# A four-layer graph network: two node tiles side by side in the f32 transposes and products of the node phases

**Profile.** The page is one execution under the profiler, slowest core; times in us unless marked ns, Lnnn a source line. Parts: engine busy times, 40 slices in busy tenths (PEclk is TensorE's granted clock), DMA queues, the critical chain, the costliest instruction groups (busy, mean ns, idle before and its releaser), DMA issues. The chain is left out here.

```text
span 9217.4 us, 249498 instructions
## 1 busy us (share of the span) xinstructions
PE 7101.9 (77%) x84292; PEld 6261.9 (68%) x84292; DVE 6545.3 (71%) x18880; ACT 3179.6 (34%) x6051; POOL 4540.8 (49%) x3929
## 2 busy tenths in 40 slices
PE   6577566666666999999977999799975666666666
PEld 6344566666666888898876888688864555555555
DVE  3899444444435999999986888488864777777775
ACT  1000111111123666666654666366631111111111
POOL 1788777777710000000003666166633777777774
PEclk9676788888857999999997999699975665555665
DMA  5412333333303323322322334133422222222221
GB/s 62 58 42 43 95 100 103 100 101 102 100 21 93 93 93 92 93 93 93 92 70 80 102 102 102 54 101 102 103 61 38 51 49 51 50 50 51 51 51 41
DMA packets 718460, 697.33 MB, mean 76 GB/s; under 512 B 394630, under 2 KB 523494, under 8 KB 717864
## 3 DMA queue, kind: packets, MB, share of 16 engines
q1 hardware_dynamic: 590488, 539.53, 21.5%
q0 software_dynamic: 125776, 150.49, 8.7%
q10 hardware_dynamic: 1728, 0.25, 0.0%
HBM read 639.21 MB, written 50.66 MB: 75 GB/s over the span
## 5 line engine op out<-in xcount | busy, mean ns | idle before, releaser
L805 POOL DMA_INDIRECT soft_G<-soft,soft_idx x1568 | 1599.2, 1020 | 540.7 <-issue 475.6
L805 POOL DMA_INDIRECT msg_G<-msg_src,msg_idx x1176 | 1229.9, 1046 | 364.4 <-issue 353.2
L1765 POOL DMA_INDIRECT sage_chunk_rows<-sage_rows,chunk_src x672 | 1026.5, 1528 | 756.8 <-PE ps L1800 435.4
L669 POOL MEMSET acc<- 96x1280 f32 x30 | 34.4, 1162 | 2570.4 <-POOLq L2192 2260.9
L1809 ACT ACTIVATE sage_G<-ps 128x384 bf16<-128x384 f32 (+1 forms) x2100 | 1018.0, 485 | 682.4 <-PE ps L1820 677.8
L1820 PE MATMUL ps<-T,sage_ohT 128*128 128x192 bf16 x8232 | 1041.8, 248 | 29.4 <-DVE sage_ohT L1732 28.1
L1612 PE MATMUL ps<-att_far,att_ohT 128*128 128x65 bf16 x15582 | 925.9, 194 | 172.0 <-DVE att_ohT L1551 112.4
L1738 DVE TENSOR_SCALAR sage_ohd<-iota,sage_cols 128x256 bf16<-128x256 bf16 x4116 | 917.2, 284 | 198.8 <-PE ps L1832 195.3
L1832 PE MATMUL ps<-sage_G,sage_ohd 128*128 128x192 bf16 x8232 | 1020.1, 245 | 1.9 <-issue 1.9
L1612 PE MATMUL ps<-acc,att_ohT 128*128 128x65 bf16 x15582 | 921.2, 194 | 0.0
L1933 PE MATMUL ps<-ident,soft_G 128*128 128x128 f32 x1568 | 379.4, 422 | 694.1 <-DMA soft_G<-soft,soft_idx 694.1
(11 more groups left out here) (463 smaller groups left out, 14793.0 us busy)
## 6 DMA issues: line engine op xcount, KB each, us to landing
sage_rows<-srow SPq DMA_DIRECT2D x336, 320.0 KB, 3.4
acc<-pair_rows SPq DMA_DIRECT2D x196, 448.0 KB
att_rows<-pair_rows SPq DMA_DIRECT2D x147, 448.0 KB, 3.8
msg_edge<-edge_attr SPq DMA_DIRECT2D x196, 256.0 KB
msg_row<-dst_rows SPq DMA_DIRECT2D x196, 256.0 KB
soft_row<-dst_rows SPq DMA_DIRECT2D x196, 256.0 KB
soft_G<-soft,soft_idx POOLq DMA_INDIRECT x1568
sage_rows<-srow SPq DMA_DIRECT2D x84, 288.0 KB
```

Source lines behind the costliest of these rows:

```text
L669: done(pool.memset(acc[0:TOP, nodes], 0.0), "zeroed")
L805: eng.indirect_dma_start(B["G"][h][:, j, :], None, src_table, bass.IndirectOffsetOnAxis(ap=B["idx"][h][:, j:j + 1], axis=0)).then_inc(gath ...
L1765: pool.indirect_dma_start(chunk_rows[n % 2][:, j, :], None, sage_rows, bass.IndirectOffsetOnAxis(ap=chunk_src[:, n, j:j + 1], axis=0)).the ...
```

**Timings so far.**

- median of 3 runs: 10362.1 us (10341.73 to 10376.41)
- profiled execution: span from the first to the last instruction: 9217.4 us
- profiled execution: time around the span: not in the profile; the median is 1144.7 us longer than the span
- TensorE busy: 7101.9 us, 77% of the span, 84292 instructions
- VectorE busy: 6545.3 us, 71%
- ScalarE busy: 3179.6 us, 34%
- GpSimd busy: 4540.8 us, 49%

**Reference program.**

```python
def mlp(x, W1, b1, W2, b2): return dot(relu(dot(x, W1) + b1), W2) + b2

h = maximum(layernorm(x), 0)                                  # layer 0: messages of an MLP
m = mlp(concat(h[src], h[dst], edge_attr), msg_W1, msg_b1, msg_W2, msg_b2)
x = x + mlp(concat(segment_sum(m, dst), h), upd_W1, upd_b1, upd_W2, upd_b2)

h = maximum(layernorm(x), 0)                                  # layer 1: cosine attention
Wh = h @ W + b
x = x + scale * (c0 * prop_pos(Wh) + c1 * prop_neg(Wh) + c2 * Wh)

h = maximum(layernorm(x), 0)                                  # layer 2: two SAGE convolutions
h1 = relu(mean_by_dst(h[src]) @ W1_l + b1_l + h @ W1_r)
x = x + relu(mean_by_dst(h1[src]) @ W2_l + b2_l + h1 @ W2_r)

h = maximum(layernorm(x), 0)                                  # layer 3: softmax over a node's edges
hm = softmax_by_dst(leaky_relu(h[src] @ a_src + h[dst] @ a_dst)) applied to h[src]
x = x + relu(concat(h, hm) @ lin_w.T + lin_b)
```

**Patch.** Pairs of node tiles share every f32 transpose and most products. `turn_pairs` turns two tiles (128 nodes by 2 x 64 features) in one transpose, so that a group has five, and hT holds features of an even tile on partitions 0 to 63 and of the odd one on 64 to 127. `paired_products` multiplies such a pair with a matrix that has the 64x64 weights twice on its diagonal and zeros elsewhere; five products make a group. There is no row of ones any more: the memsets and the wait for them go, and VectorE adds the bias, spread over all partitions, where it copied before. The bias of the last product of layer 0 is added to X in the enter phase. The folded 65x65 product of after_msg and the product of leave stay as they were. In the sage phases ScalarE copies the sums of even and odd tiles to the two halves of accS, in two instructions. PSUM takes six tiles in one bank and four in the next. The doubled weights are loaded in two halves, after ten memsets, by 38 loads instead of 27; those of enter lie in the unused end of acc. In after_sage2 the rows of hN lose two columns: the ones and the source scores go to a buffer of their own, sN, with a third store, and the store of hN comes a group earlier.

```diff
+        two = {n: sb("two_" + n, [2 * D, 2 * SPAN]) for n in PAIRED if n not in PASSING}
+        bias = {n: sb("bias_" + n, [P, D]) for n in ("att", "r1", "r2", "lin")}
...
+                *[(two[n][h * D:(h + 1) * D, h * SPAN:h * SPAN + D], w) for h in range(2)
+                  for n, w in (("src", W1[0:D]), ("dst", W1[D:2 * D]), ("upd", U1[D:2 * D]))],
+                *[(bias[n][:], bc(row(a[b]), [P, D])) for n, b in (("dst", "L0_gnn_msg_b1"), ("upd", "L0_gnn_upd_b1"), ("upd2", "L0_gnn_upd_b2"))],
...
-                act.wait_ge(s_z, 4)
+                act.wait_ge(s_z, len(PAIRED) + 2)
...
+                for n in PAIRED:
+                    dve.memset(two[n][:], 0.0).then_inc(s_z, 1)
...
-        psT = ps[0:D, 0:3, :].rearrange("p b q -> p (b q)")
-        SPAN, PB = 66, 7
+        psT = ps[:, 0:2, :].rearrange("p b q -> p (b q)")
+        PB, GQ = 6, GT // 2
...
+        def paired_products(pe, lhsT, n, m, place):
+            w = two[n][:].rearrange("k (h m) -> k h m", m=SPAN)[:, :, 0:m]
+            for q in range(GQ):
+                at = (2 * q % PB) * SPAN
+                to = ps[:, place + 2 * q // PB, at:at + 2 * SPAN].rearrange("p (h m) -> p h m", m=SPAN)[:, :, 0:m]
+                ins = pe.matmul(to, lhsT[:, q * P:(q + 1) * P], w, start=True, stop=True)
+            return ins
+
+        def turn_pairs(pe, rows_of):
+            for q in range(GQ):
+                ins = pe.transpose(psT[:, q * P:(q + 1) * P], rows_of(q), ident[:])
+            return ins
+
+        def wide_bias(n, tiles):
+            return bias[n][:].rearrange("p (o d) -> p o d", o=1).broadcast_to([P, tiles, D])
...
+                    if take is None:
+                        dve.tensor_tensor(group_of(X, g), group_of(X, g), wide_bias("upd2", GT), ALU.add)
...
-                        ins = dve.tensor_copy(group_of(keepN, g, t0, n), tiles_of(SECOND + b, n, 0, D))
+                        ins = dve.tensor_tensor(group_of(keepN, g, t0, n), tiles_of(SECOND + b, n, 0, D), wide_bias({None: "upd", "prop": "r1", "sage1": "r2", "sage2": "lin"}[take], n), ALU.add)
...
+                    if take in ("sage1", "sage2"):
+                        both = acc[0:D, bass.ds(g * (GT * P), GT * P)].rearrange("p (q h n) -> p h q n", h=2, n=P)
+                        for h in range(2):
+                            ins = act.activation(accS[s][h * D:(h + 1) * D, :].rearrange("p (q n) -> p q n", n=P), both[:, h], ACT.Copy)
+                        done(ins, "sums")
+                        return
...
-                    done(act.activation(hT[s][0:D, :], psT[:, 0:GT * P], ACT.Copy), "hT")
+                    done(act.activation(hT[s][:], psT[:, 0:GQ * P], ACT.Copy), "hT")
...
-                    for t in range(GT):
-                        ins = pe.transpose(psT[:, t * P:(t + 1) * P], hN[s][:, t, 0:D], ident[:])
-                    done(ins, "turned")
+                    done(turn_pairs(pe, lambda q: hN[s][:, 2 * q:2 * q + 2, :].rearrange("p h d -> p (h d)")), "turned")
...
-                    for t in (hT if take != "soft" else []) + (zT or []):
-                        dve.memset(t[D:D + 1, :], 1.0).then_inc(s_ones, 1)
-                        total_ones[0] += 1
...
-                    if ones[0]:
-                        pe.wait_ge(s_ones, ones[0])
...
-              [(soft, "hN", D + 2, "row", 3), (soft_dst, "tS", 1, "row", 3)])
+              [(soft[:, 0:D], "hN", D, "h", 2), (soft[:, D:D + 2], "sN", 2, "row", 3), (soft_dst, "tS", 1, "row", 3)])
```

More of the change, by code:

```diff
@@ L131, in gnn_kernel @@
         ones65 = sb("ones65", [1, D + 1])
[L134 to L138, removed]
-        w_fold = sb("w_fold", [D + 1, D + 1])
[L140 to L147, removed]
+        PAIRED = "src dst upd upd2 att r1 r2 l1 l2 own".split()
+        PASSING, PASSING_BIAS = ("src", "dst", "upd"), ("dst", "upd", "upd2")
+        two = {n: sb("two_" + n, [2 * D, 2 * SPAN]) for n in PAIRED if n not in PASSING}
+        bias = {n: sb("bias_" + n, [P, D]) for n in ("att", "r1", "r2", "lin")}
+        for k, n in enumerate(PASSING):
+            two[n] = acc[:, NPAD - 2 * D - (k + 1) * 2 * SPAN:NPAD - 2 * D - k * 2 * SPAN]
+        for k, n in enumerate(PASSING_BIAS):
+            lo = NPAD - 2 * D - len(PASSING) * 2 * SPAN - (k + 1) * D
+            bias[n] = acc[:, lo:lo + D]
+        w_lin = acc[0:D, NPAD - 2 * D:NPAD]
+        w_fold = sb("w_fold", [D + 1, D + 1])
         w_hm = sb("w_hm", [D + 1, D + 1])
@@ L490, in v_scores @@
                     rows_left(dve, 1, s, turn)
+                    rows_left(dve, 2, s, turn)
                     hold(dve)
                     for b, t0, n in parts:
-                        dve.tensor_copy(hN[s][:, t0:t0 + n, D + 1:D + 2], tiles_of(SECOND + b, n, D, D + 1))
+                        dve.tensor_copy(sN[s][:, t0:t0 + n, 1:2], tiles_of(SECOND + b, n, D, D + 1))
                         dve.tensor_copy(tS[s][:, t0:t0 + n, :], tiles_of(SECOND + b, n, D + 1, D + 2))
-                    done(dve.memset(hN[s][:, :, D:D + 1], 1.0), "row")
+                    done(dve.memset(sN[s][:, :, 0:1], 1.0), "row")
                 def a_sums(act, g, s, turn):
@@ L565, in p_z_turned @@
                     hold(pe)
[L566 to L568 removed]
+                    done(turn_pairs(pe, lambda q: zN[s][:, 2 * q:2 * q + 2, :].rearrange("p h d -> p (h d)")), "z_turned")
                 def p_upd(pe, g, s, turn):
@@ L572, in p_upd @@
                     after(pe, "x", g, 1)
-                    done(products(pe, zT[s], D + 1, w_upd2[:], SECOND), "upd")
+                    done(paired_products(pe, zT[s], "upd2", D, SECOND), "upd")
                 def p_turned(pe, g, s, turn):
@@ L675, in phase @@
                 steps[n].before += NG
-        ones = [0]
         s_acc0 = sem("acc_zeroed")
@@ L2108, in _ @@
                 dve.tensor_copy(w_msg2T[:], ps[0:D, 4, 0:D + 1]).then_inc(c_v, 1)
-                dve.tensor_copy(w_own[0:D, 0:D], ps[0:D, 5, 0:D]).then_inc(c_v, 1)
+                dve.tensor_copy(two["own"][0:D, 0:D], ps[0:D, 5, 0:D])
+                dve.tensor_copy(two["own"][D:2 * D, SPAN:SPAN + D], ps[0:D, 5, 0:D]).then_inc(c_v, 1)
                 dve.tensor_copy(w_hm[0:D, 0:D], ps[0:D, 6, 0:D]).then_inc(c_v, 1)
```

69 lines of the change are left out of this document (33 added, 36 removed).

**Predicted.** TensorE's passes were taken to bound the node phases. Savings of 62 + 71 + 39 + 53 + 38 less 4.7 gave 258 us, so 10362.1 us became 10104 us; the forecast's own range was 10060 to 10160, the overall range 10030 to 10215.

**Effect.** Run time went down by 2.7%.

| | kernel before | kernel after | ratio (95% interval) |
|---|---|---|---|
| first comparison | 10353.2 us (10341.7 to 10376.4) | 10065.7 us (10064.2 to 10069.2) | 0.9727 (0.9712 to 0.9743) |
| second (run e5) | 10482.5 us | 10204.8 us | 0.9725 (0.9697 to 0.9754) |
| third (run e10) | 10464.7 us | 10176.4 us | 0.9726 (0.9703 to 0.9748) |

The first comparison gives 287 us less, where 258 were forecast. The profile after has a span of 10065.0 us in an execution of 10066.7; the first profile of before had 9217.4 us. Their node phases can.

A forecast was written before the change was run, and what follows sets the result against it.

The forecast's parts named there:

- What bounds the kernel: Six node phases, 908 us of the 9217.4 us span: TensorE is the engine in use; the change doesn't touch the rest.
- One pass: TensorE: a pass costs the longer of load and stream, 0.216 us; ten tiles' product falls by 2.16, transposes by 1.05.
- The other edits: ScalarE's PSUM copy falls from 1.23 to about 0.74 us; VectorE's bias additions cost nothing over its copies.
- The phases: Savings by node phase: enter 62, after_msg 71, after_att 39, after_sage1 53, after_sage2 38 us, leave nothing.
- clock: Rival: denser passes raise TensorE's granted clock and halve passes, up to 58 us more, time 10046; chance 18%.
- signs of being wrong: Product passes at 0.43 us, after_sage2 waiting for a DMA, clock 1.00 in after_sage1, or span falling 258 without the time.
- The start: Weight loading before enter: 38 loads instead of 27 delay the first phase by 2 to 8 us, 4.5 taken.
- Outside the span: Whole execution: the median time's 1144.7 us beyond the profiled span was taken as unchanged by the edit.
- slower throughout by 1.124: Whole execution: if the unprofiled run were slower everywhere by that ratio, the gain would be 290 us.
- columns: Rival: a TensorE product pass costs 0.43 us, so only transposes and copies gain, 78 us, time 10284; chance 7%.
- serial: Rival: a TensorE pass pays load and both streams in turn, 0.64 us, time 10464; chance 3%.
- small stores: Rival: after_sage2's two-column store lands far later, period 22.6 instead of 11.7 us, 109 us back, time 10213; chance 7%.

The follow-up runs named there:

- e5: Kernel after, unchanged, profiled on the same chip as the kernel before: 10204.8 us, 0.9725 of the time of the kernel before.
- e10: Kernel after, unchanged, timed again in five rounds: 10176.4 us, 0.9726 of the time of the kernel before.
- e1: Kernel after with each paired product split into two of 64 streamed columns, transposes still paired: 0.9914 of the time of the kernel before.
- e4: Kernel before, unchanged, profiled on the same chip as e5: span 10493.2 us, against 10231.0 us in e5.
- e7: Kernel after with after_sage2's destination scores transposed before their store, 10 pieces of 512 B instead of 1280 of 4 B: 0.9722 of the kernel before.
- e3: Kernel after with the two index patterns written by VectorE in the loading block instead of by GpSimd in enter: 0.9707 of the kernel before.

**Why the prediction was right, step by step.**

- **What bounds the kernel.** That the change acts in the node phases alone: the stage table shows it for all but some 20 us, which are open (run e5). That TensorE's passes are what the phases pay for: e1 puts the unpaired products back and 185 us return.
- **One pass.** Forecast 0.216 us, measured 0.214, and e1 gives the same price to 64 streamed columns. The prediction's reading, that a pass costs the longer of load and stream, fits all of them. The Trainium skill (TensorE: Matmul & The Clock Gate, Back-to-back issue gap) has the spacing in a real kernel set by load and stream together, and an isolated gap that grows with the streamed columns; the prediction told only the second half. Here the f32 pass with 128 loaded columns costs the same at 64 streamed columns as at 128.
- **The other edits.** ScalarE's copy takes 0.70 us (0.74 forecast), a pair of additions of a bias 0.88 to 0.89 as forecast, and the addition into X replaced the wait for ScalarE's square in enter.
- **The phases**, forecast against e5 and e4: enter 62 and 68.8, after_msg 71 and 72.3, after_att 39 and 38.6, after_sage1 53 and 60.9, after_sage2 38 and 34.6, leave 0 and 0.1. Periods: 9.8 forecast and 9.11 measured (VectorE's L491 from 66.12 to 139.03 us over eight groups), 17.0 and 17.1, 6.7 and 6.8 to 6.9, 5.9 and 5.9 at half clock, 11.7 and 12.0.
- **The terms that were mis-sized.** enter and after_sage1 won 7 and 8 us more than forecast: there the passes of a part of the groups ran at full clock, as the rival "clock" said (the two periods of after_sage1 and the transposes of enter show it). A granted clock of 1.00 in after_sage1 was one of the prediction's own signs of being wrong, and for most groups it came. The rival came true in two phases of four and was worth at most 15 of its 58 us; in after_msg and after_sage2 the engine waits about 7 us a group for VectorE, and the transposes behind that wait ran at half clock. after_sage2 lost 7.4 us at its end where 2 were taken (bounds 0 to 5.5): the 1280 small pieces of the one-column store are what it costs, beside those of the new store, since e7 takes 17 us back with three stores left. The start cost 6.5 to 7.6 us for 4.5, inside its bounds.
- **The sum, and what was luck.** 258 were forecast, the stages of e4 and e5 give 268: the two phases that won more outweigh the end of after_sage2 and the start. The measured time of 10065.7 us lies at the edge of the forecast's range (10060 to 10160), closer to the 10046 of "clock" than to 10104. The stages decide against reading it so: the clock is worth 15 us there, and another 20 lie in no phase. That the time still fell into the range is partly luck.
- **Outside the span.** This premise was wrong: what the first profile lacked lies inside the span, in the passes with gathers. The step from it was right, since the node phases have the same length in either execution; so "slower throughout by 1.124", which would have given 290 us and lies nearer to the measured 287, is refuted as a cause.
- **The rivals** "columns", "serial" and "small stores" fell in the forms that they were given; the landing of small stores was the right place to look, at the end of the phase and not in its period.

**What to carry to other kernels.**

Price a step in passes: where a pass costs the same with half its rows filled as with all of them, two tiles side by side in it halve the step. Here that held for f32 passes of 128 loaded columns, with 64 and with 128 streamed. Read a stage's length in two executions before you set one profile against another time: here the stages under study were equal to 2 us while others moved by 300. Price a store of small pieces together with the stores beside it, not by itself.

**What was not expected of the hardware.**

GpSimd's IOTA held VectorE's multiplication of 128x10 elements for 7.49 and 16.01 us, where the same instruction takes 0.17 otherwise; the additions and reductions beside it took their 0.82. The Trainium skill (SBUF — State Buffer, SBUF: two separate sides) says that the two engines share a pair of ports, which one instruction holds to its end; the trace agrees, and e3 prices it at 23 us.

In after_sage2 the DMA share is 0.67 with three stores a group (e5), 0.15 with two before the change (e4) and 0.20 in e7, whose third store has 10 pieces a group; it moves the same data. The rows of 256 B and the 4 B pieces side by side are e4 (there the rows have 264 B), the rows and the 8 B pieces side by side, with the third store in 10 pieces, are e7; both are quiet. That leaves the 8 B and the 4 B pieces beside each other as the likely pair, which was not run by itself.
